# One stage for the expert choice, the slot lists and the next layer's keys and values, and layer-norm centring on GpSimd between gathers

### What does this kernel compute?

```python
# feed-forward part of layer 1, on x = layernorm(x)
proj = jnp.einsum('bsd,ed->bse', x, Wp)
gate_scores = jnp.einsum('bsd,ed->bse', l2norm(proj), l2norm(sim_matrix)) / temperature
top_v, top_i = jax.lax.top_k(gate_scores, 2)
gate_probs = jax.nn.softmax(top_v, axis=-1)
comb = jnp.sum(jax.nn.one_hot(top_i, E) * gate_probs[..., None], axis=-2)
h = jax.nn.gelu(jnp.einsum('bsd,edf->ebsf', x, W1) + b1[:, None, None, :], approximate=False)
eo = jnp.einsum('ebsf,efd->ebsd', h, W2) + b2[:, None, None, :]
out = jnp.einsum('ebsd,bse->bsd', eo, comb)
...
# attention of layer 2, on x = layernorm(x)
q = (x @ Wq).reshape(B, L, H, hd).transpose(0, 2, 1, 3)
kv = (ctx @ Wkv).reshape(B, Lc, 2, H, hd).transpose(2, 0, 3, 1, 4)
k, v = (kv[0], kv[1])
q = _rmsnorm(q, q_gamma)
k = _rmsnorm(k, k_gamma)
attn = softmax(jnp.einsum('bhld,bhmd->bhlm', q, k) * scale, axis=-1)
out = jnp.einsum('bhlm,bhmd->bhld', attn, v)
```

### What does the change do?

`top_two` and `slot_lists` become one stage, `choose_slots`. Layer 2's keys and the values of six of the eight blocks are made in it too, with their weights loaded in the route stage. The sum over the two choices is formed ahead of the softmax of the shares. Two tables are made on GpSimd in place of ScalarE, and one product of the lists on ScalarE in place of VectorE. The inverse root of the keys' norms is a power on GpSimd in place of a square root on ScalarE and a reciprocal on VectorE, and it is spread and multiplied in at the start of the expert stage.

In `combine_project` every tile has its own gather buffer and semaphore, so that gathers no longer wait for the adds. GpSimd centres a tile of the block two in front behind each pair of gathers; ScalarE centres only the last two blocks. The last two value blocks of layer 2 and all keys of layer 3 come ahead of the blocks.

```diff
+KEY_CHUNK = 352
+EARLY_VALUES = 6
+EARLY_SPREADS = 3
...
+            else:
+                sp.dma_start(t["w_next"][:], d["l2x_W"]).then_inc(loads, 16)
+                sp.dma_start(t["cols"][:, 0:2], d["l2x_gamma"]).then_inc(loads, 16)
+                sp.wait_ge(loads, 32)
...
+        idle = u["xnT"][:].bitcast(BF16)
+        lo_hot = [idle[:, p * P * CH:(p + 1) * P * CH].rearrange("p (l n) -> p l n", n=CH) for p in range(2)]
...
+            pool.iota(top_rank[:], pattern=[[0, NT], [-1, E]], base=E, channel_multiplier=0, allow_small_or_imprecise_dtypes=True).then_inc(rank_ready, 1)
+            step(pool.iota(iota_hi[:], pattern=[[1, NHI]], base=0, **wide))
+            pool.memset(zero[:], 0.0).then_inc(zero_ready, 1)
             step(pool.iota(iota_lo[:], pattern=[[1, P]], base=0, **wide))
-            step(pool.iota(iota_hi[:], pattern=[[1, NHI]], base=0, **wide))
+            step(pool.iota(tile[:], pattern=[[1, CH]], base=0, **wide))
+            step(pool.iota(token[:], pattern=[[0, 1]], base=1, channel_multiplier=1, allow_small_or_imprecise_dtypes=True))
             step(pool.memset(reset[:], 1.0))
+            step(pool.memset(reset[:, 1, 0:1], 0.0))
+            pool.memset(power[:], -0.5).then_inc(power_ready, 1)
+            pool.tensor_copy(lo_table[:], iota_lo[:].unsqueeze(2).broadcast_to([P, P, CH])).then_inc(lo_table_ready, 1)
+            pool.tensor_copy(tile_table[:], tile[:].unsqueeze(2).broadcast_to([P, CH, NHI])).then_inc(tile_table_ready, 1)
             step(pool.iota(iota_g[:, 0:PAIRS], pattern=[[1, PAIRS]], base=0, **wide))
             step(pool.iota(iota_g[:, PAIRS:NB + 1], pattern=[[1, (SINGLES + 1) // 2], [0, 2]], base=PAIRS, **wide))
             step(pool.iota(iota_g[:, NB + 1:], pattern=[[-1, SINGLES]], base=SINGLES - 1, **wide))
-            step(pool.iota(tile[:], pattern=[[1, CH]], base=0, **wide))
-            step(pool.iota(token[:], pattern=[[0, 1]], base=1, channel_multiplier=1, allow_small_or_imprecise_dtypes=True))
-            step(pool.memset(reset[:, 1, 0:1], 0.0))
             step(pool.iota(spare_row[:], pattern=[[0, NHI]], base=NTOK + 1, channel_multiplier=1, allow_small_or_imprecise_dtypes=True))
+            pool.wait_ge(power_ready, 1)
+            pool.wait_ge(k_ready, 1)
+            pool.tensor_tensor(kroot[:], kroot[:], power[:].broadcast_to([P, KB]), ALU.pow).then_inc(k_inverted, 1)
...
+            sp.dma_start(by_tile(u["rows"][0:NTOK, :]), rows[:]).then_inc(stored, 16)
+            sp.wait_ge(zero_ready, 1)
             sp.dma_start(by_tile(u["rows"][NTOK:NTOK + BLK, :]), zero[:].unsqueeze(1).broadcast_to([P, TB, RW])).then_inc(stored, 16)
...
+            def key(c):
+                sc.wait_ge(k_made, c + 1)
+                if c >= 2:
+                    sc.wait_ge(k_summed, c - 1)
+                sc.activation(ksq[c % 2][:], ps[:, 5 + c % 2, 0:KB], ACT.Square).then_inc(k_squared, 1)
+                sc.activation(kT[:, c * KB:(c + 1) * KB], ps[:, 5 + c % 2, 0:KB], ACT.Copy).then_inc(k_kept, 1)
+
+            def values(b):
+                sc.wait_ge(v_made, b + 1)
+                sc.activation(vall[:, b * BLK:(b + 1) * BLK], ps[0:KEYS, VALUE_BANK[b % 2], :], ACT.Copy).then_inc(v_kept, 1)
+
+            def widen(p):
                 sc.wait_ge(hi_found, 1)
                 sc.activation(hi_wide[p][:], hi[:, p * CH:(p + 1) * CH].unsqueeze(2).broadcast_to([P, CH, NHI]), ACT.Copy).then_inc(hi_spread, 1)
-            take(0, 1)
+
+            def by_token(p):
+                sc.wait_ge(hot_ready, p + 1)
+                sc.activation(hi_num[p][:, :, 0, :], hi_hot[p][:], ACT.Copy, scale=token[:]).then_inc(hi_half, 1)
+
+            sc.wait_ge(iotas, 1)
+            sc.activation(hi_table[:], iota_hi[:].unsqueeze(1).broadcast_to([P, CH, NHI]), ACT.Copy).then_inc(table_ready, 1)
+            for c in range(4):
+                key(c)
+            sc.wait_ge(shifted, 1)
+            sc.activation(p2[:], p2[:], ACT.Exp).then_inc(exp_ready, 1)
+            for c in range(4, NK):
+                key(c)
+            sc.wait_ge(k_summed, NK)
+            sc.activation(kroot[:], ps[:, 7, 0:KB], ACT.Identity, bias=u["eps"][:]).then_inc(k_ready, 1)
+            for b in range(EARLY_VALUES):
+                values(b)
+            sc.wait_ge(iotas, 6)
+            widen(0)
+            widen(1)
+            by_token(0)
+            by_token(1)
+            sc.wait_ge(listed, 1)
+            sc.activation(nums[:].rearrange("p h k -> p k h"), ps[:, 4, 0:2 * NHI].rearrange("p (k h) -> p k h", k=2), ACT.Copy).then_inc(taken, 1)
...
+            def counts():
+                pe.wait_ge(sel_ready, 1)
+                pe.matmul(ps[:, 1, 0:W], u["tri"][:], flat(sel), start=True, stop=True).then_inc(sums, 1)
+                pe.matmul(ps[:, 2, 0:W], u["ones"][:], flat(sel), start=True, stop=True).then_inc(sums, 1)
+
+            def key(c):
+                if c >= 2:
+                    pe.wait_ge(k_kept, c - 1)
+                pe.matmul(ps[:, 5 + c % 2, 0:KB], wn[:, 128:256], u["ctxT"][:, c * KB:(c + 1) * KB], start=True, stop=True).then_inc(k_made, 1)
+
+            def key_sum(c):
+                pe.wait_ge(k_squared, c + 1)
+                first_col = P - HEADS - HEADS * c
+                pe.matmul(ps[:, 7, 0:KB], u["to_heads"][:, first_col:first_col + P], ksq[c % 2][:], start=(c == 0), stop=(c == NK - 1)).then_inc(k_summed, 1)
+
+            def values(b):
+                if b >= 2:
+                    pe.wait_ge(v_kept, b - 1)
+                for i, n in enumerate(tiles(b)):
+                    ins = pe.matmul(ps[0:KEYS, VALUE_BANK[b % 2], i * P:(i + 1) * P], u["ctxT"][:, n * KEYS:(n + 1) * KEYS], wn[:, 256:384], start=True, stop=True)
+                ins.then_inc(v_made, 1)
 
             def product(p):
                 pe.wait_ge(lo_ready[p], 1)
-                pe.wait_ge(hi_ready, 2 * p + 2)
+                pe.wait_ge(hi_half, p + 1)
+                pe.wait_ge(hi_ready, p + 1)
                 for i in range(CH):
                     ins = pe.matmul(ps[:, 4, 0:2 * NHI], lo_hot[p][:, :, i], hi_num[p][:, i, :, :].rearrange("p k h -> p (k h)"),
                                     start=(p == 0 and i == 0), stop=(p == 1 and i == CH - 1))
-                ins.then_inc(listed[p], 1)
-
+                if p == 1:
+                    ins.then_inc(listed, 1)
+
+            for c in range(4):
+                key(c)
+                if c >= 1:
+                    key_sum(c - 1)
+            counts()
+            for c in range(4, NK + 1):
+                if c < NK:
+                    key(c)
+                key_sum(c - 1)
+            for b in range(EARLY_VALUES):
+                values(b)
             product(0)
             product(1)
+            pe.wait_ge(k_inverted, 1)
+            pe.wait_ge(v_kept, EARLY_VALUES)
+            for c in range(EARLY_SPREADS):
+                ins = pe.matmul(ps[:, 1 + c, 0:KB], u["to_features"][:, c, :], kroot[:], start=True, stop=True)
+            ins.then_inc(k_spread, 1)
...
+            pick(sc_, v1, one)
+            step(v.scalar_tensor_tensor(best[:], one[:], -1e30, sc_, ALU.mult, ALU.add))
+            pick(best[:], v2, two)
+            v.tensor_tensor(sel[:].rearrange("p e n -> p n e"), one[:], two[:], ALU.add).then_inc(sel_ready, 1)
+            v.tensor_tensor(p2[:], v2[:], v1[:], ALU.subtract).then_inc(shifted, 1)
             v.wait_ge(sums, 2)
             step(v.tensor_tensor_scan(flat(rank), flat(u["reset"]), ps[:, 2, 0:W], 0.0, ALU.mult, ALU.add))
...
             def low(p):
-                v.tensor_tensor(lo_hot[p][:], lo_table[:], lo_16[:, p * CH:(p + 1) * CH].unsqueeze(1).broadcast_to([P, P, CH]),
+                v.tensor_tensor(lo_hot[p], lo_table[:], lo_16[:, p * CH:(p + 1) * CH].unsqueeze(1).broadcast_to([P, P, CH]),
                                 ALU.is_equal).then_inc(lo_ready[p], 1)
 
             def high(p):
                 v.wait_ge(hi_spread, p + 1)
-                step(v.tensor_tensor(hi_hot[p][:], hi_table[:], hi_wide[p][:], ALU.is_equal))
-                v.tensor_scalar(hi_num[p][:, :, 0, :], hi_hot[p][:], token[:], None, ALU.mult).then_inc(hi_ready, 1)
+                v.tensor_tensor(hi_hot[p][:], hi_table[:], hi_wide[p][:], ALU.is_equal).then_inc(hot_ready, 1)
+                if p == 0:
+                    v.wait_ge(tile_table_ready, 1)
+                v.wait_ge(hot_ready, p + 1)
                 v.tensor_tensor(hi_num[p][:, :, 1, :], hi_hot[p][:], tile_table[:], ALU.mult).then_inc(hi_ready, 1)
 
+            v.wait_ge(lo_table_ready, 1)
             low(0)
+            v.wait_ge(table_ready, 1)
             high(0)
+            high(1)
             low(1)
-            high(1)
+            v.tensor_copy(u["dest"][:], lo[:])
+            v.wait_ge(iotas, 10)
...
+            v.wait_ge(exp_ready, 1)
+            step(v.tensor_scalar(p1[:], p2[:], 1.0, None, ALU.add))
+            step(v.reciprocal(p1[:], p1[:]))
```

(126 more changed lines are left out.)

110 lines of the change are left out of this document (35 added, 75 removed).

### What does the profiler show before the change?

The page is one execution under the profiler, slowest core; times in us unless marked ns, Lnnn a source line. Parts: engine busy times, 40 slices in busy tenths (PEclk is TensorE's granted clock), DMA queues, the critical chain, the costliest instruction groups (busy, mean ns, idle before and its releaser), DMA issues. The chain is left out here.

```text
span 1403.5 us, 26250 instructions
## 1 busy us (share of the span) xinstructions
PE 1075.3 (77%) x8905; PEld 780.0 (56%) x8905; DVE 878.5 (63%) x2038; ACT 774.0 (55%) x1518; POOL 818.4 (58%) x1190
## 2 busy tenths in 40 slices
PE   5682588997449998535699878879997884999995
PEld 5431476664438887324466644647775552655563
DVE  6789869997541211434599968969996685333331
ACT  3378567887635454324588867648887541232221
POOL 5200437887335552846177759838887454688775
PEclk9796799999669999767799989999999996999998
DMA  3000010110138886212001111000110311455542
GB/s 117 9 0 0 3 17 15 20 21 12 50 103 241 242 227 177 55 38 48 6 15 21 21 24 16 1 3 17 21 20 17 150 38 42 93 103 101 105 92 22
DMA packets 98101, 81.63 MB, mean 58 GB/s; under 512 B 54585, under 2 KB 77122, under 8 KB 97714
## 3 DMA queue, kind: packets, MB, share of 16 engines
q1 hardware_dynamic: 82386, 62.19, 15.9%
q0 software_dynamic: 15584, 17.78, 7.5%
HBM read 56.69 MB, written 15.66 MB: 52 GB/s over the span
## 5 line engine op out<-in xcount | busy, mean ns | idle before, releaser
L1743 PE MATMUL ps<-topk_up_sb,topk_wu 128*128 128x512 f32 x256 | 121.0, 608 | 6.9 <-DVE topk_rank_a L1853 5.7
L1538 POOL DMA_INDIRECT out<-topk_shared,l3f_route_slots x64 | 100.9, 1576 | 20.0 <-issue 15.5
L1893 DVE TENSOR_TENSOR sb_xnT<-topk_ga,ps 128x512 f32<-128x512 f32 x64 | 44.0, 687 | 93.8 <-ACT topk_ga L1627 85.6
L1627 ACT ACTIVATE topk_ga<-ps 128x512 f32<-128x512 f32 x64 | 38.5, 602 | 115.5 <-PE ps L1743 79.9
L2252 ACT ACTIVATE l1f_g_h<-ps,l1f_g_wd 128x256 f32<-128x256 f32 (+1 forms) x156 | 61.5, 455 | 71.9 <-DMA l1f_g_wd<-l1f_W 37.9
L2283 DVE TENSOR_TENSOR l1f_g_y<-ps,l1f_g_wd 128x256 f32<-128x256 f32 (+1 forms) x39 | 15.6, 401 | 132.6 <-PE ps L2225 109.8
L2216 PE MATMUL ps<-l1f_g_xgT,l1f_g_wu 128*128 128x256 f32 (+1 forms) x312 | 70.7, 370 | 9.4 <-ACT l1f_g_xgT L2244 6.7
L2160 POOL DMA_INDIRECT l1f_g_xg<-l1f_rows,l1f_route_slots x71 | 67.9, 956 | 15.6 <-issue 10.5
L554 POOL TENSOR_TENSOR l2x_half<-l2x_prob 128x608 f32<-128x608 f32 x32 | 40.8, 1276 | 60.8 <-ACT l2x_prob L673 60.8
L1534 POOL DMA_INDIRECT topk_xg<-l3f_rows,l3f_route_slots x64 | 63.9, 998 | 19.7 <-issue 18.0
L1743 PEld LDWEIGHTS ps<-topk_up_sb,topk_wu 128*128 128x128 f32 x256 | 45.5, 193 | 50.7 <-issue 42.9
(11 more groups left out here) (526 smaller groups left out, 3396.0 us busy)
## 6 DMA issues: line engine op xcount, KB each, us to landing
l1f_g_wd<-l1f_W SPq DMA_DIRECT2D x39, 322.0 KB
l1f_g_wu<-l1f_W SPq DMA_DIRECT2D x39, 256.0 KB
topk_wu<-l3f_W SPq DMA_DIRECT2D x16, 512.0 KB
l1f_y_rows<-l1f_g_y SPq DMA_DIRECT2D x32, 128.0 KB
topk_wd<-l3f_W SPq DMA_DIRECT2D x16, 256.0 KB
l3f_rows<-l3f_route_own_rows SPq DMA_DIRECT2D x1, 2304.0 KB
sb_x<-x SPq DMA_DIRECT2D x8, 256.0 KB, 7.2
sb_l0f_up<-sb_l0f_up SPq DMA_DIRECT2D x128, 9.6 KB
```

Source lines behind the costliest of these rows:

```text
L1538: pool.indirect_dma_start(out=out_rows, out_offset=spot(g, i), in_=y[g % 2][:, i, :], in_offset=None, compute_op=ALU.add).then_inc(y_added ...
L1743: ins = pe.matmul(ps[:, 2 * (c % 2) + i, :], wu[g % W][:, (i * CX + c) * P:(i * CX + c + 1) * P], xgT[g % 2][:], start=True, stop=True)
```

### How long did it take before?

| | us |
|---|---|
| median of 3 runs | 1372.54 |
| lowest, highest | 1369.9, 1374.32 |
| span of the profiled execution | 1403.5 |
| route scores, from the profile's timeline, from about | 349 |
| choice and lists, from about | 371 |
| experts, from about | 405 |
| combine and queries, from about | 561 |
| attention of layer 2, from about | 694 |

### What was predicted before the run?

VectorE was taken to pace the lists and GpSimd's gathers to bound the combine stage. Combine -12.3 + 10.4 - 7 = -9 us, lists -2: -11 us profiled, taken as -8: 1364 us, range 1348 to 1382.

### What happened to the run time?

Change in run time: +6.2%.

The changed kernel takes 1456.11 us in the median (1452.12 to 1459.53, 4 runs) against 1371.22 us for the kernel before (1367.47 to 1374.32, 4 runs). The ratio is 1.0621, with a 95% interval of 1.0592 to 1.065: 85 us slower. The profiled execution has a span of 1453.9 us.

What follows compares the result with a forecast made beforehand.

Steps and rivals of the forecast that it cites:

- keys and values that move into the list stage: List stage, ScalarE: seven key chunks and six values, expected nearly done when the 4.08 us of widening are due.
- The gain expected from GpSimd's idle time: Combine stage: half of GpSimd's 24.7 us of waiting for VectorE's adds goes, -12.3 us.
- a tail of 24.7 us: Combine stage, last gather to last query copy: shrinks by 7 us as the backlog of adds goes.
- took off only 3 us: Whole kernel: -11 us in the profiled execution taken as -8 us, since the timed kernel may have fewer standstills.
- Its opposite case: Combine stage already bounded by gathers, centring straight onto that chain, 2 us from lists against it: 1381 us; slower 0.24.
- The centring's 10.4 us: Combine stage: 24 tiles of centring on GpSimd, 0.434 us each, add 10.4 us to the gather chain.
- the gathers can run only two to three blocks ahead of the scales: Combine stage: through this limit a standstill as long as before would also push towards slower; no size of its own.
- The 2 us expected from the joined stage: Between route scores and experts: joining removes a barrier, an Exp wait and small operations, about 2.5 us; counted as -2 us.
- Fewer instructions in the blocks: Combine blocks: keys, most values and most centring leave, so ScalarE and TensorE run fewer instructions; no size of its own.

### Why was the prediction wrong?

The prediction said 1364 us, faster, with a range of 1348 to 1382 us. The kernel takes 1456.11 us.

**The main cause** is work given to GpSimd, in two places that cost about the same. (The combine stage is counted here from its first gather to the attention's first matmul.) A power of 128x352 elements on GpSimd takes 56.8 us and stands before the barrier that starts the experts: with a square root on ScalarE and a reciprocal on VectorE (2.34 us) in its place the kernel took 1419.8 us, 36.3 us less. The centring of 24 tiles between the gathers lengthens the combine stage from 100.4 to 141.7 us: with only the centring back on ScalarE the kernel took 1413.1 us, 43.0 us less. With both put back it took 1373.7 us, against 1371.6 us for the kernel before in the same comparison.

**The power was never costed.** The prediction named keys and values that move into the list stage and priced them at nothing, and it left out the one operation of a new kind in the diff, which took 56.8 us. The profile before had no row with a power on GpSimd. That is a reason to widen the range and to name a slow power as a way to lose: the price of the work it replaces, 2.34 us for the reciprocal, would have been too low by 24 times. Its row, and the wait behind it (us, times), are these:

```profile
L1977 POOL TENSOR_TENSOR l1f_route_kroot<-l1f_route_kroot,l1f_slots_power x1: 56832/56832/56832, 389.1 to 389.1; 128x352 f32<-128x352 f32 x1
...
  PEld ps L2078: 39.5, 1
```

That is 56.8 us / 352, or 161 ns for each element of a partition. VectorE's reciprocal of the same tile takes 2.34 us / 352, or 6.6 ns. The Trainium skill ("Perfetto Trace Analysis", section "GPSIMD Engine Instruction") advises to treat a GpSimd instruction's reported span as unreliable. Here the span agrees with what depends on it: TensorE starts 0.06 us after its end (389.08 + 56.83 = 445.91, 445.97), and with the power gone the experts start 36.1 us earlier.

**The gain expected from GpSimd's idle time was read from a disturbed profile.** The prediction took 24.7 us of GpSimd waiting and a tail of 24.7 us, from the last gather to the last query copy, from the first profile of the kernel before, and expected 12.3 and 7 us of them back. Profiled again, the same kernel has no such wait, its gathers run from 565.9 to 647.8 us in one go, and the tail is 17.3 us (647.8 to 665.1). The combine stage takes 100.4 us, not 132.2 us. So nothing was there to win. The sign was in sight: the profiled span lay 31 us above the median, and GpSimd's 24.7 us of waiting were most of that. The prediction mentioned it and took off only 3 us. It also said that ScalarE's next instruction was not there; no row shows that, and why ScalarE stood still is open. Its opposite case, a stage already bounded by the gathers, was the true one, and it had the direction. Its size, 1381 us, was far too small, since it had neither the power nor the waits told next.

**The centring's 10.4 us was the right term, but a quarter of the cost.** The prediction put 24 centrings into the gather chain at their own time. One adds 3.07 - 2.58 = 0.49 us to a pair of gathers, so 24 of them 11.8 us. What the prediction missed is a loop. It noted that the gathers can run only two to three blocks ahead of the scales (the inverse root and shift that centre a block), and did not follow that wait. GpSimd may not centre a block before its scales exist. The root for these stands on ScalarE behind the keep copy of the block in front, and the scales on VectorE behind the query sum of that block, and both need GpSimd's last centring of it. So each turn holds the 12.3 us of four loaded gather pairs and another 4.3 us of waiting (five times, 21.4 us), 16.6 us in all. The sum 11.8 + 21.4 = 33.2 us fits the gathers, which take 114.7 us in place of 81.9 us. Another 8.5 us come at the end: from the last gather to the attention 27.0 us pass in place of 18.5 us, because the last two blocks are still to be centred when the gathers are through: ScalarE does it from 728.2 us, 7.3 us after the start of the last gather, to 738.4 us. With the root and the scales issued ahead of that work the waits vanished and the kernel took 1437.2 us, 18.9 us less, with the centring still on GpSimd. Its gathers took 95.3 us, against 82.6 us with all centring on ScalarE, so the centrings alone lengthen them by 12.7 us. The lower clock is not the cause: TensorE's mean granted clock in the stage (1 is 2.4 GHz) was 0.83 in the second profile of the kernel before and 0.61 in the changed kernel, but without the power and GpSimd's centring it was 0.67, and the stage took 99.9 us.

Here is the loop on VectorE, in the timeline after. The statistics of the next block are done at 650.7 us. The engine then waits 10.0 us for the squares of the block before, with the scales behind them in its order:

```profile
650.36 0.35 DVE L2572 BATCH_NORM_AGGREGATE l2x_c_mv<-l2x_c_st 128x2 f32<-128x6 f32 x4
660.72 0.69 DVE L2582 TENSOR_REDUCE l2x_c_qsum<-l2x_c_qsq 128x64 f32<-128x512 f32 x1 [10.00 <-ACT l2x_c_qsq L2518]
```

**The 2 us expected from the joined stage were wrong in sign.** The prediction had the lists of slots ready 2 us earlier. The parts taken out did come out: from the subtraction behind the second choice to the scan it takes 1.37 us (382.61 to 383.98) in place of 5.20 us. Two things took it back. Two VectorE operations of 0.42 us lasted 3.49 and 2.18 us beside GpSimd's table copies, 4.8 us in all. And ScalarE was not free when the widening was due: it worked through the six value copies until 394.15 us, while the numbers to be widened were ready at 391.6 us, and VectorE waited 2.16 us for it. The slots were ready at 408.0 us, 4.0 us later than in the second profile of the kernel before (1.6 us of it, a later start of the stage). With the tables written by iota the two operations ran in 0.42 us each; the wait for ScalarE is read from the traces alone. Without the power and GpSimd's centring the first expert gather still came at 415.1 us in place of 405.6 us, 9.5 us later: the reciprocal (2.34 us) then stands ahead of the slots on VectorE, and behind it, ahead of the barrier, the first spreads of the keys on TensorE. That kernel took 1.0037 times the time before, about 5 us more.

**Fewer instructions in the blocks gave no time back.** With all centring on ScalarE again, but keys and values still made early and the gathers without a limit, the combine stage took 100.0 us, as before the change. This fits with keys and values having been made there while the stage waited for gathers: in the second profile of the kernel before VectorE waits 35.3 us for gathered rows.

### What carries over to other kernels?

When an engine issues a stream that bounds a stage, all other work put on it costs its full time, and a wait put between its instructions can cost more than the work: follow what the awaited result stands behind on each engine, and back to the engine that waits. List every operation of a kind that the profile does not have yet. Where no row gives its price, leave the range wide for it, above all where a barrier follows. If a profiled span lies well above the timed median, the difference sits somewhere in the trace, and a gain must not be read from that stretch until a second profile shows it.

### What did the runs show of the hardware?

- A power on GpSimd (128x352, float32) took 56.8 us, 161 ns for each element of a partition. A centring of 128x128 with a multiply and an add took 0.45 us, 3.5 ns for each.
- While GpSimd copied 128x4096 elements into a table (3.60 us), a VectorE operation of two SBUF inputs that started 0.38 us later lasted 3.49 us in place of 0.42 us, and the same happened under the next copy. Under an iota of 4.17 us, which reads nothing, both took 0.42 us. The Trainium skill ("SBUF — State Buffer", section "SBUF: two separate sides") describes a port pair that both engines share, held by one of them at a time, for a VectorE operation with two SBUF inputs against a GpSimd operation that reads SBUF. The copies and the iota agree with it. By the same section the holder keeps the pair for the whole instruction. The power of 56.8 us, from 389.08 us on, reads SBUF too, and VectorE's operations of two SBUF inputs that started after it took 0.62 and 2.29 us, against 0.59 and 2.29 us in the kernel before, so for that one the measurement differs:

```profile
390.06 0.62 DVE L2124 TENSOR_TENSOR l1f_slots_picked<-l1f_route_two,l1f_slots_rank 128x256 f32<-128x256 f32 x1
...
391.89 2.29 DVE L2132 TENSOR_TENSOR sb_xnT<-l1f_slots_lo_table,l1f_slots_lo 128x4096 bf16<-128x4096 bf16 x1
```

- One execution of the kernel before had ScalarE stand still for 22.6 us beside running gathers, with shorter standstills behind it. Neither the second profile of that kernel nor the kernel with unlimited gathers and all centring on ScalarE had one. What causes it and what ends it was not tested and stays open.
